# Mixture-of-experts layers with stationary gate/up weights, an fp32 down product and a weight ring of three

## The diff under test

- Gate/up: the weights are stationary and 256 tokens move. The 176 hidden rows are cut as 112 + 64. Gate and up have a part of 112 each, and their 64-row rests share one part of 128 columns. The result comes out with hidden units on the partitions, so it is not transposed and not split.
- Down: plain fp32 matmuls on the unsplit weights, with the hidden block (112 and 64 rows, the second padded by zeroed rows of the weights and the hidden block) stationary.
- The weights land in a ring of three buffers; the down weights arrive in three pieces.
- Row transposes of an expert share one bank, so that one split copies them all; the split of gate/up weights sorts them into their stationary parts with two instructions an engine.
- The loops over pairs of experts are written out for all 32 experts on every engine; the rounds' loop stays.

The removed lines are left out here; they stand in the functions shown above.

```diff
-EW = DC * GU + 2 * D
+F_TAIL = P // 2
+F_MAIN = F_EXP - F_TAIL
+assert F_HALF < F_MAIN <= P and F_TAIL < F_MAIN
+RING = 3
...
+        third_raw, at = part(at, DC * GU + 2 * D)
+        gates, at = part(at, E + 1, ST)
+        assert at <= OVER
+        gate_h = x_tok[:, :, :].rearrange("p i d -> p (i d)").rearrange("p (k r n) -> p k r n", k=2, r=2)
+        gate_sb, h_sb = gate_h[:, 0], gate_h[:, 1]
+        weights_in = [raw[:, 1], raw[:, 0], third_raw]
...
+        def stationary(weights, c, part):
+            if part < 2:
+                return weights[:, (2 * c + part) * F_MAIN:(2 * c + part + 1) * F_MAIN]
+            return weights[:, 2 * DC * F_MAIN + c * P:2 * DC * F_MAIN + (c + 1) * P]
+        def natural(weights):
+            by_half = weights[:, 0:DC * GU].rearrange("p (c k n) -> p c k n", c=DC, k=2)
+            return by_half[:, :, :, 0:F_MAIN], by_half[:, :, :, F_MAIN:F_EXP]
+        def sorted_parts(weights):
+            return [t.rearrange("p (c k n) -> p c k n", c=DC, k=2)
+                    for t in (weights[:, 0:2 * DC * F_MAIN], weights[:, 2 * DC * F_MAIN:DC * GU])]
+        def down_pieces(w, of):
+            more = F_MAIN - F_HALF
+            return ((w[0:F_HALF, 0:D], of[:, 0:D]), (w[F_HALF:F_MAIN, 0:D], of[0:more, D:2 * D]),
+                    (w[0:F_TAIL, D:2 * D], of[more:F_HALF, D:2 * D]))
...
+            def gate_up(e):
+                if e >= RING:
+                    sp.wait_ge(s["ewlo"], e - RING + 1)
+                elif e < 2:
                     sp.wait_ge(s["wlo"], e + 2)
...
+                sp.dma_start(weights_in[e % RING][:, 0:DC * GU], w_gate_up[e]).then_inc(gus[e % RING], 16)
+            def down(e):
+                if e >= RING:
+                    sp.wait_ge(s["dn_mm"], e - RING + 1)
+                elif e == RING - 1:
+                    sp.wait_ge(s["zeroed"], 1)
+                w = weights_in[e % RING][:, DC * GU:]
+                for to, of in down_pieces(w, w_down[e]):
+                    sp.dma_start(to, of).then_inc(dns[e % RING], 16)
+            def rows(e):
+                if e >= 2:
                     sp.wait_ge(s["t_mm"], e - 1)
                     sp.wait_ge(s["taken"], e - 1)
...
+                sp.dma_start(rows_in[:, e % 2].rearrange("p m d -> p (m d)"), row_view[e]).then_inc(ins[e % 2], 16)
             for e in range(2):
...
+                gate_up(e)
+                down(e)
+            if layer == 0:
+                sp.wait_ge(cleared, CLEARED)
+            gate_up(2)
+            down(2)
             sp.wait_ge(sent, 16 * TILES * TOP_K * (layer + 1))
             for e in range(2):
...
+                rows(e)
             sp.wait_ge(s["x"], TILES // 2)
             sp.dma_start(sums[0][0:TOK, :].rearrange("(i p) d -> p i d", p=P), x_tok[:, :, :]) \
                 .then_inc(x_stored, 16)
...
+            for e in range(2, 4):
+                rows(e)
+                gate_up(e + 1)
+            for e in range(4, E + 1):
+                if e < E:
+                    rows(e)
+                if e + 1 < E:
+                    gate_up(e + 1)
+                if e > 4:
+                    down(e - 2)
+            down(E - 1)
...
+            def hidden_part(out, par, part, n):
                 for c in range(DC):
...
+                    x = slice(c * MAIN, c * MAIN + n)
+                    last = matmul3(out, stationary(we_hi[:, par], c, part), stationary(we_lo[:, par], c, part),
+                                   xe_hi[:, par, x], xe_lo[:, par, x], c == 0, c == DC - 1)
+                return last
+            def gate_up(e):
+                par = e % 2
+                pe.wait_ge(s["whi"], e + SHT + 1)
+                pe.wait_ge(s["ewlo"], e + 1)
+                pe.wait_ge(s["thi"], e + 1)
+                pe.wait_ge(s["tlo"], e + 1)
+                if e >= 2:
+                    pe.wait_ge(s["h"], e - 1)
+                hidden_part(bank[2 + par][0:F_MAIN, 0:MAIN], par, 0, MAIN)
+                hidden_part(bank[2 + par][:, MAIN:2 * MAIN], par, 2, MAIN).then_inc(s["eg_mm"], 1)
+                hidden_part(bank[4 + par][0:F_MAIN, 0:MAIN], par, 1, MAIN).then_inc(s["eu_mm"], 1)
+            def down_rows(e):
+                par = e % 2
+                w = weights_in[e % RING][:, DC * GU:]
+                pe.wait_ge((s["dn0"], s["dn1"], s["dn2"])[e % RING], 48 * (e // RING) + 48)
+                if e == 0:
+                    pe.wait_ge(s["zeroed"], 2)
+                pe.wait_ge(s["h"], e + 1)
+                if e >= 2:
+                    pe.wait_ge(s["copied"], ST * (e - 1))
+                for m in range(ST):
+                    of = slice(m * D, (m + 1) * D)
+                    x = slice(m * P, (m + 1) * P)
+                    nc.tensor.matmul(bank[6 + par][:, of], h_sb[0:F_MAIN, par, x], w[0:F_MAIN, 0:D], start=True, stop=False)
+                    x = slice(MAIN + m * P, MAIN + (m + 1) * P)
+                    last = nc.tensor.matmul(bank[6 + par][:, of], h_sb[0:F_MAIN, par, x], w[0:F_MAIN, D:2 * D],
+                                            start=False, stop=True)
                 last.then_inc(s["dn_mm"], 1)
...
+            turn_rows(0)
+            turn_rows(1)
+            for e in range(E):
+                gate_up(e)
+                if e + 2 < E:
+                    turn_rows(e + 2)
+                if e:
+                    down_rows(e - 1)
...
+            def split_gate_up(e):
+                act.wait_ge((s["gu0"], s["gu1"], s["gu2"])[e % RING], 16 * (e // RING) + 16)
+                if e >= 2:
+                    act.wait_ge(s["eu_mm"], e - 1)
+                for to, of in zip(sorted_parts(we_hi[:, e % 2]), natural(weights_in[e % RING])):
+                    last = nc.scalar.activation(to, of, ACT.Copy)
+                last.then_inc(s["whi"], 1)
+            def split_rows(e):
                 act.wait_ge(s["t_mm"], e + 1)
...
+                if e >= 2:
+                    act.wait_ge(s["eu_mm"], e - 1)
+                nc.scalar.activation(xe_hi[:, e % 2, :], bank[e % 2][:, :], ACT.Copy).then_inc(s["thi"], 1)
+            def silu(e):
+                act.wait_ge(s["eg_mm"], e + 1)
+                if e == 0:
+                    act.wait_ge(x_stored, 16 * (layer + 1))
+                if e >= 2:
+                    act.wait_ge(s["h"], e - 1)
+                nc.scalar.activation(gate_sb[:, e % 2, :], bank[2 + e % 2][:, :], ACT.Silu).then_inc(s["gate"], 1)
+            def copy_result(e):
+                par = e % 2
+                act.wait_ge(s["dn_mm"], e + 1)
+                act.wait_ge(s["taken"], e + 1)
+                if e >= 2:
+                    act.wait_ge((s["out0"], s["out1"])[par], 16 * ST * (e // 2))
+                for m in range(ST):
+                    nc.scalar.activation(rows_out[:, par, m, :], bank[6 + par][:, m * D:(m + 1) * D], ACT.Copy,
+                                         scale=gates[:, e, m:m + 1]).then_inc(s["copied"], 1)
+            split_gate_up(0)
+            split_gate_up(1)
+            split_rows(0)
+            split_rows(1)
+            for e in range(E):
+                if e >= 2:
+                    copy_result(e - 2)
+                silu(e)
+                if e + 2 < E:
+                    split_gate_up(e + 2)
+                    split_rows(e + 2)
...
+            def split_rows(e):
+                if e >= 2:
+                    dve.wait_ge(s["eu_mm"], e - 1)
+                dve.wait_ge(s["thi"], e + 1)
+                nc.vector.tensor_tensor(xe_lo[:, e % 2, :], bank[e % 2][:, :], xe_hi[:, e % 2, :].bitcast(F32),
+                                        ALU.subtract).then_inc(s["tlo"], 1)
+            def take(e):
+                par = e % 2
+                dve.wait_ge((s["in0"], s["in1"])[par], 16 * (e // 2) + 16)
+                nc.vector.tensor_copy(gates[:, e, :], rows_in[:, par, :, D + e])
+                nc.vector.tensor_tensor(row_ids[:, e, :], rows_in[:, par, :, ID], unfilled[:, e, 0:ST],
                                         ALU.max).then_inc(s["taken"], 1)
...
+            def hidden(e):
+                par = e % 2
+                dve.wait_ge(s["gate"], e + 1)
+                dve.wait_ge(s["eu_mm"], e + 1)
+                if e >= 2:
+                    dve.wait_ge(s["dn_mm"], e - 1)
+                if e == 0:
+                    dve.wait_ge(s["zeroed"], 2)
+                nc.vector.tensor_tensor(h_sb[0:F_MAIN, par, 0:MAIN], gate_sb[0:F_MAIN, par, 0:MAIN],
+                                        bank[4 + par][0:F_MAIN, 0:MAIN], ALU.mult)
+                nc.vector.tensor_tensor(h_sb[0:F_TAIL, par, MAIN:2 * MAIN], gate_sb[0:F_TAIL, par, MAIN:2 * MAIN],
+                                        bank[2 + par][F_TAIL:P, MAIN:2 * MAIN], ALU.mult).then_inc(s["h"], 1)
+            def split_gate_up(e):
                 dve.wait_ge(s["whi"], e + SHT + 1)
...
+                if e >= 2:
+                    dve.wait_ge(s["eu_mm"], e - 1)
```

(156 more changed lines are left out.)

239 lines of the change are left out of this document (42 added, 197 removed).

## The computation

```python
x = x + attn_a(layernorm(x)); x = x + ffn(layernorm(x))
x = x + attn_b(layernorm(x)); x = x + ffn(layernorm(x))
# ffn: T = 1024, D = 256, F = 176, E = 32, TOP_K = 6, C = 2 * (T * TOP_K // E) = 384
scores = softmax(x2d @ wg_router.T); topk_w, topk_idx = top_k(scores, 6)   # weights normalised
xe = zeros((E, C, D)).at[flat_idx, safe_pos].add(x_rep)
g = einsum('ecd,edf->ecf', xe, w_gate)
u = einsum('ecd,edf->ecf', xe, w_up)
ye = einsum('ecf,efd->ecd', silu(g) * u, w_down)
y = sum(ye[flat_idx, safe_pos] * topk_w) + shared_expert(x2d)
```

## The kernel as it stood

| | |
|---|---|
| median of 3 runs | 1026.32 us (1022.38 to 1028.13) |
| span of the profiled execution | 1025.6 us |
| TensorE matmul busy | 777.9 us (76%) |
| VectorE busy | 631.4 us (62%) |
| ScalarE busy | 528.8 us (52%) |
| GpSimd busy | 433.4 us (42%) |
| bytes moved by DMA | 130.93 MB |

### Profiler output for the unedited kernel

How to read it: one execution, slowest core, us unless ns; L and a number is a source line. 1 busy time by engine, 2 the same in 40 slices (tenths; PEclk the granted TensorE clock), 3 DMA queues, 4 the chain that set the end, 5 groups by cost and what they waited for, 6 DMA issues and landing times.

```text
span 1025.6 us, 17930 instructions
## 1 busy us (share of the span) xinstructions
PE 777.9 (76%) x4492; PEld 652.9 (64%) x4492; DVE 631.4 (62%) x2105; ACT 528.8 (52%) x1607; POOL 433.4 (42%) x340
## 2 busy tenths in 40 slices
PE   4886492998888507689999989999568389898941
PEld 3453371888877405467887778888456388787830
DVE  4445641767766375679768679676554267676622
ACT  2231131777766333666666666676123277676721
POOL 2000676566666522223123123120077367666651
PEclk9898695999999757999999999999869699999955
DMA  9944444798988530000000000000043579898755
GB/s 347 425 180 164 153 167 164 209 225 218 223 211 200 96 118 1 1 1 0 2 1 1 2 1 1 1 2 1 16 150 143 176 197 232 217 222 209 182 91 160
DMA packets 65591, 130.93 MB, mean 128 GB/s; under 512 B 8132, under 2 KB 36420, under 8 KB 63872
## 3 DMA queue, kind: packets, MB, share of 16 engines
q1 hardware_dynamic: 41104, 93.87, 27.4%
q0 software_dynamic: 24432, 36.44, 17.3%
HBM read 75.35 MB, written 54.92 MB: 127 GB/s over the span
## 4 chain that ended last, share of the span: by engine, by line
PE 36%; DVE 16%; issue 15%; DMA 14%; POOL 9%; ACT 6%; SPq 1%; DVEq 1%; POOLq 1%; ACTq 1%
POOL token_rows L1738 7%; PE bank L319 6%; DMA raw<-in_w_gate_up 6%; PE bank L321 5%; PE bank L320 5%; DMA over<-token_rows 3%; PE bank L841 3%; PE bank L806 3%; PE bank L830 2%; PE bank L521 2%; DVE over L1626 2%; PE bank L640 2%; PE bank L818 2%; DMA slot_rows<-over,row_ids 1%; DVE halves L1460 1%
## 5 line engine op out<-in xcount | busy, mean ns | idle before, releaser
L319 PE MATMUL bank<-halves 88*128 88x256 f32 (+2 forms) x548 | 191.5, 349 | 32.8 <-DVE halves L1460 16.2
L321 PE MATMUL bank<-halves 88*128 88x256 f32 (+2 forms) x548 | 172.1, 314 | 0.0
L320 PE MATMUL bank<-halves 88*128 88x256 f32 (+2 forms) x548 | 171.8, 314 | 0.0
L1738 POOL DMA_INDIRECT token_rows<-xn,slot_ids x96 | 96.7, 1007 | 145.2 <-issue 88.9
L319 PEld LDWEIGHTS bank<-halves 128*128 128x128 f32 (+1 forms) x548 | 107.3, 196 | 53.3 <-issue 38.0
L320 PEld LDWEIGHTS bank<-halves 128*128 128x128 f32 (+1 forms) x548 | 108.1, 197 | 1.1
L321 PEld LDWEIGHTS bank<-halves 128*128 128x128 f32 (+1 forms) x548 | 107.1, 195 | 1.1
L1115 ACT ACTIVATE over<-bank 128x128 f32<-128x128 f32 x192 | 50.4, 278 | 70.6 <-PE bank L321 70.6
L1442 DVE TENSOR_TENSOR over<-over,bank 128x176 f32<-128x176 f32 x128 | 42.7, 333 | 71.8 <-ACT over L995 70.5
L1840 POOL TENSOR_TENSOR over<-over 128x512 f32<-128x512 f32 x16 | 20.5, 1284 | 141.6 <-DVE over L1594 141.6
L1138 ACT ACTIVATE over<-over,nb,rqs 128x256 f32<-128x256 f32 (+1 forms) x128 | 72.6, 578 | 10.3 <-DVE nb L1614 10.3
(11 more groups left out here) (221 smaller groups left out, 2064.8 us busy)
## 6 DMA issues: line engine op xcount, KB each, us to landing
raw<-in_w_gate_up SPq DMA_DIRECT2D x64, 352.0 KB, 3.9
over<-token_rows SPq DMA_DIRECT2D x64, 320.0 KB, 3.1
token_rows<-over SPq DMA_DIRECT2D x10, 1536.0 KB, 22.8
raw<-in_w_down SPq DMA_DIRECT2D x64, 176.0 KB
over<-in_w_qkv_b SPq DMA_DIRECT2D x1, 4096.0 KB, 12.4
raw<-in_w_shared SPq DMA_DIRECT2D x6, 384.0 KB, 4.9
w_out_b_sb<-in_w_out_b SPq DMA_DIRECT2D x1, 2048.0 KB, 25.4
raw<-in_w_gate_up POOLq DMA_DIRECT2D x5, 352.0 KB, 4.4
```

The costliest lines, as they stand in the source:

```text
L319: nc.tensor.matmul(out, hi, rhs_lo, start=start, stop=False)
L320: nc.tensor.matmul(out, lo, rhs_hi, start=False, stop=False)
L321: return nc.tensor.matmul(out, hi, rhs_hi, start=False, stop=stop)
L1738: nc.gpsimd.indirect_dma_start(out=token_rows, out_offset=bass.IndirectOffsetOnAxis(ap=slot_ids[:, i, k:k + 1], axis=0), in_=xn[:, xn_tile ...
```

## Timing with the edit

The kernel now needs 1.3% less time.

| | before | changed |
|---|---|---|
| median | 1026.29 us (1022.38 to 1028.13) | 1014.8 us (1013.67 to 1015.47), 4 runs each |
| ratio | | 0.987, 95% interval 0.9832 to 0.9908 |
| span of the profiled execution | 1025.6 us | 1013.8 us |
| first to last scatter-add of the expert loop, MoE 1 and 2 | 164.2, 166.4 us | 157.9, 158.8 us |
| one expert, over the first 24 of a loop | 5.12, 5.19 us | 4.96, 5.01 us |

The account below looks back on a forecast made before the run. TensorE and the transfers were taken as joint bound, the rest as waits; 5.1 us an expert falls to 4.6, and 0.5 us times 64 experts is 32 us, giving 994 us, 80% between 972 and 1018.

Parts of the forecast that it names:

- The old wait goes: Expert loop: ScalarE's wait for gate/up weights, 14.1 of 80 us, can go because their load issues an expert earlier.
- TensorE gains nothing: Expert loop: TensorE takes 4.2 us an expert before and 4.3 to 4.6 us after the change.
- The bound behind the old wait: Expert loop: TensorE at 4.3 to 4.6 us and transfers at 4.5 us leave 4.6 us an expert.
- the DMA share as a floor: Expert loop: the transfers stay, 0.88 of 5.1 us or 4.5 us an expert.
- The earlier load as pure gain: Expert loop: the ring of three issues the gate/up load an expert earlier, helping remove 0.9 us of waiting.
- The smaller pieces and written-out code: Expert loop: with two-record fp32 matmuls, these cost more than waits give back: 5.3 us an expert, 1040 us; slower 0.10.
- The overflow rounds as even: Overflow rounds: five transfers issued instead of three, but some hops dropped, about even.

## Afterwards

### Why the prediction had the way right and the size wrong

**The main cause.** The change took away the wait that set the loop before, and the loop then turned on another one: the round trip of the two result buffers. ScalarE copies an expert's scaled result into a buffer, GpSimd issues its two scatter-adds, and the buffer is free for the expert after next when they have landed. In the changed kernel that takes 1.9 us to the second scatter-add, 6.4 us (median) until it has landed, and 1.7 us to the next start: 10.0 us for two experts, 5.0 us for one, which is what an expert took. With four buffers instead of two the copy drops out of the turn, the kernel took 993.4 us instead of 1014.8 us, and one expert 4.5 instead of 5.0 us. The forecast was 994 us, so a gain of the missing size lay in this wait. That the two totals agree is partly chance: in the profiled executions the loops of the four-buffer kernel gave 40 us, not 32, and 7 us were lost outside them.

**The old wait goes: right.** The prediction held that ScalarE's wait for gate/up weights, 14.1 us of 80 before, would vanish with the ring. After the change the split of the weights shows 0.0 us of idle time before it. One reading was off: the load was queued behind a wait for VectorE's reading of the row numbers (66.6 us of 100 in the SyncE queue), not for the row transposes, and it stands behind that wait still (55.8 us).

**TensorE gains nothing: right.** The prediction put it at 4.2 us an expert before and 4.3 to 4.6 us after. The kernel without weight loads, where TensorE was busy 100 us of 100 at full clock, gave 4.27 us. The fp32 down product costs 0.43 us a matmul of 256 columns, in two records, against 0.12 us for one fp32r matmul, in one. The Trainium skill, "FP8 and Floating Point Precision", TensorE Precision Notes, counts four passes for true fp32; the ratio of 3.6 agrees with that. Taking half of that product away left the expert loop of the first layer at 158.3 us (157.9 with it).

**The bound behind the old wait: the step that failed.** The prediction set two bounds beside each other, TensorE at 4.3 to 4.6 us and the transfers at 4.5 us (the DMA share of 0.88 times 5.1 us), and took 4.6 us an expert as what would be left. The round trip of the result buffers was not in the sum at all, and it measured 5.0 us. The trace of the kernel before had it: ScalarE's copy idled 6.9 us of 80, about half of it for a scatter-add, and a turn read there took 2.20 us to the second scatter-add, 5.58 us to its landing and the copy, and 2.07 us to the next start, 9.85 us for two experts. That is 4.9 us an expert, above both bounds that were used. After the change the copy idled 39.0 us of 80, 37.5 of them for scatter-adds.

The other half of that step, the DMA share as a floor, failed too. The share was 0.96 at 225 GB/s in the changed kernel and 1.01 at 248 GB/s with four result buffers, while the time fell. In its fastest stretch (850 to 900 us) the four-buffer kernel moved 261 GB/s and ran 348 matmul records, at 30 an expert 4.3 us each, below the 4.5 us. Over the whole loop it took 4.5 us an expert, so how near the transfers then are to a bound of their own is open.

**The earlier load as pure gain: wrong.** The prediction counted only what the ring takes away. But the landing of a pair's second scatter-add grew from 5.3 us before to 6.4 us after (medians, first layer), and the time at which the weight loads go out acts on it. With the gate/up load 1.9 us later behind the row load, and two result buffers as in the change, landings took 5.6 us and the kernel 998.7 instead of 1014.8 us. With four result buffers the same delay gave nothing (999.7 beside 993.4 us). With the weight loads left out a scatter-add's second tile landed in 4.5 us. What in the timing does it is not shown: rows, gate/up and down weights went out together before the change too, 0.5 us apart, but ahead of the second scatter-add and not 0.6 us behind it, and with the later load they still go out together. The Trainium skill, "DMA: Bandwidth & Descriptors", Queues, rings and completion order, says that each DMA engine takes turns between the queues that have work, a packet at a time; the longer landings beside the loads agree with it, though no run here shows the turns themselves.

**The smaller pieces and written-out code, the way to the slower side: not what happened.** The prediction named these as what might cost more than the waits give back. Bringing the down weights in one transfer instead of three made the kernel no faster, 1020.5 us. The cost of the written-out code was not tried alone; instruction fetches were 0.6% and 0.7% of the DMA engines' time in the two loops.

**The overflow rounds as even: slightly wrong.** These are the rounds over third tiles behind each loop. From the last scatter-add of the loop to GpSimd's end of the layer the changed kernel took 15.2 and 26.9 us, before 13.6 and 23.7 us: 4.9 us lost over three rounds. GpSimd starts the rows' load behind four others, 2.9 us into a round, where it was 1.8 us:

```profile
986.42 0.77 POOL L1718 TENSOR_TENSOR pool_turn<-expert_ids 128x1 f32<-128x1 f32 x1
986.93 0.79 POOL L1721 DMA_DIRECT2D over<-in_w_gate_up  x1
987.55 1.80 POOL L1725 DMA_DIRECT2D over<-in_w_down  x3
989.35 0.59 POOL L1726 DMA_DIRECT2D over<-token_rows  x1
```

**Where the profiled 11.8 us lie.** The profiled executions differ by 1025.6 - 1013.8 us. The two loops gave 6.3 and 7.6 us, the rounds took 4.9 back. Some 5 us come from the opening before the first loop: the first row scatter of the first MoE began at 105.7 us before and 100.6 us after, and between 99.7 and 106.2 us in six kernels that share the changed one's opening. That part is scatter between executions, not gain. The remaining 2.3 us or so were lost, most of them between the first MoE and the second loop, and were not traced further.

### What to carry to other kernels

When a change removes the wait that ends last, list for each ring of buffers the full round trip (write, issue, landing, release) and divide it by the number of buffers: the largest quotient is the new time of a turn, and it belongs in the sum beside busy times. Here that quotient was 4.9 us in the kernel before, hidden under a loop of 5.1 us. Don't turn a DMA busy share into a floor. Count the accumulators as rings too: with four result buffers GpSimd still waited for the last landing in each of two. A landing that closes a loop is no constant; it depends on the loads beside it and on when they go out, so the place of a prefetch in the queue is worth a trial of its own.

### What was not expected of the hardware

The mean busy share of the DMA engines reads up to 1.05 (four result buffers, 850 to 900 us) and rose with throughput from 225 to 261 GB/s, so 0.95 left room. A scatter-add of 128 rows of 1 KB landed in 3.9 and 4.0 us beside row loads alone and in 5.2 and 5.5 us beside the weight loads as well (medians from issue, second layer, 850 to 950 us); those on which the changed kernel's loop waited took up to 7.3 us. Starting one load 1.9 us later in a loop of 5 us was worth 1.6% of the whole kernel.
